# Picks and scatters of the first chunk moved out of the routing stage, and part of VectorE's work there given to GpSimd

**Trace summary.** The page is one execution under the profiler, slowest core; times in us unless marked ns, Lnnn a source line. Parts: engine busy times, 40 slices in busy tenths (PEclk is TensorE's granted clock), DMA queues, the critical chain, the costliest instruction groups (busy, mean ns, idle before and its releaser), DMA issues.

```text
span 1097.1 us, 26346 instructions
## 1 busy us (share of the span) xinstructions
PE 1029.4 (94%) x8255; PEld 564.8 (51%) x8255; DVE 940.6 (86%) x1369; ACT 873.2 (80%) x1629; POOL 587.7 (54%) x624
## 2 busy tenths in 40 slices
PE   3489999997999999979999999999999999999998
PEld 2267777775778888723333333333333333333333
DVE  6868876565877888799999999999999999999992
ACT  4456666666777777639999999999999999999997
POOL 0557777704433334234647565765666475657446
PEclk9689999998999999959999999999999999999999
DMA  9124556555776666414444444444444444344421
GB/s 262 34 86 146 200 208 232 188 172 181 207 198 184 181 183 186 116 50 102 112 113 101 111 101 96 110 115 107 100 110 115 102 109 108 95 99 115 100 59 41
DMA packets 128281, 143.68 MB, mean 131 GB/s; under 512 B 17248, under 2 KB 82208, under 8 KB 128160
## 3 DMA queue, kind: packets, MB, share of 16 engines
q1 hardware_dynamic: 119968, 125.34, 43.4%
q0 software_dynamic: 8192, 16.79, 5.0%
HBM read 64.46 MB, written 43.55 MB: 98 GB/s over the span
## 4 chain that ended last, share of the span: by engine, by line
PE 54%; ACT 2%; DVE 1%; issue 0%; DVEq 0%
PE ps_out L558 26%; PE ps_t L540 23%; PE ps_s L530 2%; PE ps_t L521 2%; ACT oT L614 1%; DVE maxima L655 1%; ACT probs L632 0%; DVE attn L682 0%; DVE recip L678 0%; DVE total L317 0%; DVEq L219 0%; DVE shift L665 0%; DVEq L653 0%
## 5 line engine op out<-in xcount | busy, mean ns | idle before, releaser
L655 DVE TENSOR_REDUCE maxima<-ps_s 128x2 fp32r<-128x1024 f32 x512 | 587.4, 1214 | 12.3 <-PE ps_s L530 12.3
L632 ACT ACTIVATE probs<-ps_t 128x512 f32<-128x512 f32 x1024 | 538.5, 600 | 50.6 <-PE ps_t L540 31.7
L540 PE MATMUL ps_t<-q_stack,k_stack 32*128 32x512 f32 x1024 | 330.1, 497 | 0.5 <-ACT probs L632 0.5
L558 PE MATMUL ps_out<-probs,v_one 128*18 128x256 f32 x4096 | 321.7, 387 | 5.1 <-ACT oT L614 2.1
L540 PEld LDWEIGHTS ps_t<-q_stack,k_stack 32*128 32x128 f32 x1024 | 153.0, 182 | 227.6 <-ACT probs L632 129.3
L530 PE MATMUL ps_s<-k_stack,q_stack 32*128 32x512 f32 x1024 | 260.9, 506 | 7.6 <-DVE maxima L655 5.2
L1122 POOL DMA_INDIRECT slots_dram<-xn,slot_in x128 | 136.5, 1066 | 83.7 <-issue 40.9
L1613 POOL TENSOR_TENSOR t_w<-tile_w_raw,t_w 128x768 fp32r<-128x768 f32 x39 | 72.6, 1862 | 149.6 <-ACT t_w L1709 149.6
L429 POOL DMA_INDIRECT routed<-routed_dram,slot_tile x128 | 122.0, 953 | 36.6 <-issue 34.4
L558 PEld LDWEIGHTS ps_out<-probs,v_one 128*18 128x18 f32 x4096 | 69.2, 96 | 130.1 <-ACT probs L632 76.9
L473 POOL TENSOR_TENSOR attn<-turned,recip 128x256 f32<-128x256 f32 x31 | 19.9, 641 | 186.4 <-DVE recip L671 186.4
(11 more groups left out here) (173 smaller groups left out, 1492.5 us busy)
## 6 DMA issues: line engine op xcount, KB each, us to landing
k_stack<-k_terms SPq DMA_DIRECT2D x64, 256.0 KB, 3.8
q_stack<-q_terms SPq DMA_DIRECT2D x64, 256.0 KB, 4.5
tile_w_raw<-experts_dram SPq DMA_DIRECT2D x39, 384.0 KB, 3.3
tile_xt<-slots_dram SPq DMA_DIRECT2D x39, 256.0 KB, 3.8
routed_dram<-y_out SPq DMA_DIRECT2D x39, 256.0 KB, 3.4
xn<-x_dram SPq DMA_DIRECT2D x16, 256.0 KB, 5.3
scale_of<-scale_dram SPq DMA_DIRECT2D x16, 256.0 KB, 4.7
s_res<-x_dram SPq DMA_DIRECT2D x16, 256.0 KB, 3.1
```

The lines of the kernel that those rows point to most:

```text
L540: pe.matmul(ps_t[:, at, :], k_stack[rows, g, m * P:(m + 1) * P], q_stack[rows, g, :], start=True, stop=True, tile_position=(j * ROWS, 0)). ...
L558: mm = pe.matmul(ps_out[j * ROWS:j * ROWS + 2 * PAIR_ROWS, cols], v_one[:, par, m, g * GROUP + j, c0:c0 + 2 * PAIR_ROWS], probs[:, m, j, c ...
L632: act.activation(probs[:, m, j, :], ps_t[:, at, :], ACT.Exp).then_inc(t_freed, 1)
L655: dve.tensor_reduce(maxima[:, par, j * NB + n:(j + 1) * NB + n + 1:NB], ps_s[:, at], AX_X, ALU.max).then_inc(s_freed, 1)
```

**Timings so far.**

| | before |
|---|---|
| median of 3 runs (lowest to highest) | 1099.83 us (1099.49 to 1102.78) |
| the profiled execution's own time | 1098.98 us |
| its span | 1097.1 us |
| busy: TensorE, VectorE, ScalarE, GpSimd | 94%, 86%, 80%, 54% |
| scatters (128) busy on GpSimd | 136.5 us |
| routing block, shared block | 0 to about 60 us, about 60 to about 256 us |

**Task.**

```python
xn = _layernorm(x, axis=-1)
# attention: layernorm again, q, k, v, softmax over 512 keys in each batch
x = x + attention(xn, ...) + ffn(xn, ...)

def ffn(x, ...):
    shared = sum(_ffn(xf, sw1[i], sw2[i], sw3[i]) for i in range(2))
    logits = xf @ router_w.T + expert_bias
    rw, sel = jax.lax.top_k(logits, 2)
    rw = softmax(rw)
    # each token gets the rw-weighted sum of its two experts' _ffn, plus shared

def _ffn(x, w1, w2, w3):
    return silu(x @ w1.T) * (x @ w3.T) @ w2.T
```

**Modification.** The routing block no longer picks chunk 0 and no longer scatters. VectorE normalises one tile in four instead of two, GpSimd one; GpSimd also makes the low part of the shared weights (`split_shared`), after chunk 2. The old logits are read after batch 2 of a chunk instead of batch 1. In the shared block chunk 0 is picked in units 0, 1, 2 and 4, and the picks of chunks 1 to 3 start four units (one round) later; all 128 scatters are issued in the shared block.

```diff
@@ route_block, gpsimd
-            picker["scatter"](pool, 0, EARLY)
+            def normalise(n):
+                pool.wait_ge(coef_step, (n // CHUNK + 1) * COEF)
+                t = n * NB + 1
+                pool.tensor_scalar(xn[:, t, :], xn[:, t, :], coef[:, 1, t:t + 1], coef[:, 2, t:t + 1],
+                                   ALU.mult, ALU.add).then_inc(normed[2], 1)
+            def split_shared():
+                pool.wait_ge(shared_hi_ready, 1)
+                pool.tensor_tensor(shared_w[:, 0, 1], shared_raw[:, :, :], shared_w[:, 0, 0].bitcast(F32), ALU.subtract)
+            for c in range(CHUNKS):
+                for j in range(CHUNK):
+                    normalise(c * CHUNK + j)
+                if c == CHUNKS - 2:
+                    split_shared()
@@ route_block, tensor
-                for part in normed:
-                    pe.wait_ge(part, (n + 1) * NB // 2)
+                for part, tiles in zip(normed, (1, 2, 1)):
+                    pe.wait_ge(part, (n + 1) * tiles)
...
-                    if c == 1:
-                        pe.wait_ge(consts, 1)
-                        picker["count_before"](pe, 0)
@@ route_block, vector
-                for t in range(n * NB, n * NB + NB // 2):
-                    dve.tensor_scalar(...)
+                t = n * NB
+                dve.tensor_scalar(...)
...
-                    if j == 1 and c >= 2:
+                    if j == 2 and c >= 2:
                         read_logits(c - 2)
-                    if (c, j) == (2, 1):
-                        picker["begin_vector"](dve)
-                        dve.wait_ge(consts, 1)
-                        dve.wait_ge(logits_read, 1)
-                        for part in range(PARTS - 1):
-                            pick(dve, 0, part)
-                    if (c, j) == (2, 2):
-                        pick(dve, 0, PARTS - 1)
...
             second_variance()
-            split_shared()
             second_scale()
@@ shared_block
-    FIRST_UNIT = 0
+    FIRST_UNIT = UNITS
+    FIRST_PARTS = {0: (0, 1), 1: (2, 3), 2: (4, 5, 6), 4: (7,)}
@@ while_vector
+            if n == -1 and u == 0:
+                begin_vector(dve)
+            for part in FIRST_PARTS.get(n * UNITS + u, ()):
+                pick(dve, 0, part)
             unit = n * UNITS + u - FIRST_UNIT
             if 0 <= unit < PICK_UNITS:
                 pick(dve, 1 + unit // PARTS, unit % PARTS)
@@ while_tensor
+            if n == 0 and u == 3:
+                count_before(pe, 0)
@@ scatter
-            picker["scatter"](pool, EARLY, TOP_K * TB)
+            picker["scatter"](pool, 0, TOP_K * TB)
```

More of the change, by code:

```diff
@@ L39 @@
 TOP_K = 2
-EARLY = 14
 BANKS = 3
@@ L751, in route_block @@
         coef_step = sem("coef_step")
-        normed = [sem("normed_dve"), sem("normed_act")]
+        normed = [sem("normed_dve"), sem("normed_act"), sem("normed_pool")]
         turned = sem("r_turned")
@@ L939, in normalise @@
                 dve.wait_ge(coef_step, (n // CHUNK + 1) * COEF)
-                for t in range(n * NB, n * NB + NB // 2):
-                    dve.tensor_scalar(xn[:, t, :], xn[:, t, :], coef[:, 1, t:t + 1], coef[:, 2, t:t + 1],
-                                      ALU.mult, ALU.add).then_inc(normed[0], 1)
+                t = n * NB
+                dve.tensor_scalar(xn[:, t, :], xn[:, t, :], coef[:, 1, t:t + 1], coef[:, 2, t:t + 1],
+                                  ALU.mult, ALU.add).then_inc(normed[0], 1)
             def read_logitsT(c):
@@ L958, in read_logits @@
                 dve.tensor_tensor(dst, src, bias, ALU.add).then_inc(logits_read, 1)
[L960 to L964, removed]
             for c in range(CHUNKS):
@@ L1157, in shared_block @@
         (sel1, sel2, upto, slot1, slot2, m1, m2, slot_no1, slot_no2, region, ps_place, step, placed,
-         scattered, by_token, by_expert, pick, count_before) = (picker[k] for k in (
+         scattered, by_token, by_expert, pick, count_before, begin_vector) = (picker[k] for k in (
             "sel1", "sel2", "upto", "slot1", "slot2", "m1", "m2", "slot_no1", "slot_no2", "region",
-            "ps_place", "step", "placed", "scattered", "by_token", "by_expert", "pick", "count_before"))
+            "ps_place", "step", "placed", "scattered", "by_token", "by_expert", "pick", "count_before",
+            "begin_vector"))
         count, tiles, tiles_upto, slots_over, moved_by = (sb(name, [P, E]) for name in (
```

**Forecast.** The prediction took GpSimd's serial scatter queue, through SyncE's wait for its end, to bound the kernel: 251 minus 236 is 15 us slower, perhaps 1 us less, so 1099.8 + 14.2 = 1114 us, range 1105 to 1119.

**Effect.** New time over old: 1.0167, so slower.

| | before | after |
|---|---|---|
| median of the runs on the chip | 1099.66 us (4 runs, 1098.49 to 1102.78) | 1118.24 us (4 runs, 1116.37 to 1119.97) |
| ratio to before | | 1.0167 (1.0151 to 1.0184) |
| profiled execution, its span | 1098.98, 1097.1 us | 1116.37, 1114.5 us |
| shared block's first matmul | 60.3 us | 51.2 us |
| first and last scatter start | 35.5, 220.6 us | 69.5, 248.6 us |

The kernel became 18.6 us slower. Routing did become 9.1 us shorter; the price is paid some 190 us later.

The account below looks back on a forecast made before the run.

Parts of the forecast that it names:

- Routing becomes 10 us shorter: Routing, set by VectorE's instruction stream: the shared stage was to start near 50 us, 10 us sooner.
- The batch of statistics: VectorE in routing: one 1.05 us batch was to fill the wait for the old logits.
- The next chunk's 1 us: Routing: the later chunk was to gain another 1 us in the same way.
- The first slots are known 19 us into the shared block: Shared stage: first list of slots ready 19 us in, at about 69 us, its picks falling into the first two rounds.
- 127 steps of 1.41 us: GpSimd's serial scatter queue: from 69 us, last start at 248 us, with end and landing about 251 us.
- The first tile's load is issued near 251 us and not at 236: SyncE needs all scatters before loading the first expert tile: that load moves 15 us later.
- The extra picks cost the shared block's first rounds 2.5 us: VectorE's picks in the first rounds: 2.5 us off routing's 10 us in the 1092 us case; faster had chance 0.08.
- The sum, 15 less perhaps 1 us: Whole kernel: 251 minus 236 is 15 us slower, perhaps 1 us less: 1099.8 + 14.2 = 1114 us.
- perhaps 1 us less as scatters run closer together: Scatter queue: closer scatters while the other engines stand were to take perhaps 1 us off the 15 us loss.
- the tail behind the late `zT`: Shared stage's end: VectorE stands behind the late scale, and the whole tail of the stage follows the load's 15 us delay.
- The 10 us won in routing end in front of this wait: Shared stage: routing's 10 us were to be lost before the wait for the scale behind SyncE's load.
- 12 us of slack: End of the scatter queue: slack of about 12 us was to become a wait of SyncE and VectorE.

**Why the prediction was right.**

The main cause of the outcome: GpSimd's 128 scatters, the indirect DMAs that write the tokens into their experts' slots, are one serial queue, and moving the first list of slots and the 14 early scatters into the shared block let that queue end 28 us later (last start 248.6 instead of 220.6 us). SyncE waits for all of them in round 15 of the shared block, ahead of loading the first two routed tiles, and stood there 22.4 us. The load of the last batch's scale is issued behind that; VectorE waited 23.1 us for it before it could make `zT` (the scaled tokens from which q, k and v are projected), and TensorE 22.9 us for `zT`. With that wait and the two tiles' loads moved to the end of SyncE's order, and nothing else changed, the kernel took 1102.2 us instead of 1118.2. With the first chunk's picks put back into routing and all scatters left in the shared block, the queue started 11.0 us sooner and ended 10.4 us sooner, and the kernel took 1107.5 us.

Point by point, as the prediction had them:

- Routing becomes 10 us shorter, the third chunk's normalising starting at 30.8 us. It came at 31.36 us, and the shared block began at 51.2 instead of 60.3 us: 9.1 us. The batch of statistics was expected to fill the wait for the old logits. That wait did not become shorter, 2.93 us where it had been 2.12: VectorE reached it at nearly the same time (24.65 against 24.56 us), as its normalising ahead of it takes 1.17 us instead of 2.14, and the logits were read at 27.58 us and not at 26.68. The batch was still work taken from behind the wait. The next chunk's 1 us is there (9.97 us between the two stretches instead of 11.07).
- The first slots are known 19 us into the shared block, at about 69 us. Measured: 18.3 us in, at 69.5 us. That this is within 0.5 us is in part luck: the block began 1.2 us later than forecast and the list took 0.7 us less.
- 127 steps of 1.41 us. Measured: 179.1 us / 127 = 1.41 us.
- The first tile's load is issued near 251 us and not at 236. Measured: 251.7 us, 15.6 us later, and the last `zT` 15.8 us later.
- The extra picks cost the shared block's first rounds 2.5 us. The `zT` of round 14, ahead of the wait, came 6.8 us sooner than before (226.4 against 233.2 us) with a start 9.1 us sooner: 2.3 us.
- The sum, 15 less perhaps 1 us, was mis-sized: 1114 us against 1118.2 measured, inside the range of 1105 to 1119, but by 0.8 us only. Two parts of the difference are seen. The step "perhaps 1 us less as scatters run closer together" brought nothing: the last nine starts are 1.27 us apart, but the mean of the whole queue is still 1.41 us, which was the figure used. And the tail behind the late `zT` was taken as unchanged: the routed block's first expert matmul is 17.8 us later (276.2 against 258.4), 2.0 us more than `zT`. TensorE had stood 22.9 us, and began that tail at 1.2 GHz (granted clock 0.50 from 261.8 to 265.8 us; before, 1.00 from 246 to 250 us): the two matmuls of the batch's first projection took 2.08 us together, where the same two took 1.12 us before. The rest lies within the spread of the runs: the profiled one after took 1116.4 us, the median is 1118.2.
- "The 10 us won in routing end in front of this wait" holds for the other engines only: `zT` of round 14 came 6.8 us sooner, and the time won was spent waiting. It does not hold for the queue. Once the queue sets the end, whatever brings its first scatter forward counts: with only the picks and scatters moved, and VectorE keeping the second tile and the low part of the shared weights and reading the logits a batch sooner, the shared block began 2.9 us later and the kernel took 1120.8 us instead of 1118.2. Routing's gain is in the queue's start; it was outweighed, since that start moved 34 us back in all.

The `zT` of round 14, after and before:

```profile
226.41 0.68 DVE L1272 TENSOR_TENSOR zT<-xnT,scale_of 128x512 f32<-128x512 f32 x1
...
233.23 0.68 DVE L1272 TENSOR_TENSOR zT<-xnT,scale_of 128x512 f32<-128x512 f32 x1
```

Windows of the kernel after: 23 us of waiting, the tail, and the routed block's first 25 us; then the first 4 us of the tail, after and before. The columns are the window, its length, busy us of PE, PEld (TensorE's weight loads), DVE, ACT and POOL with their instructions, the granted clock, the DMA share and GB/s.

```profile
238.00:261.00 23.00, 0.87 (x3) 0.39 (x3) 0.00 (x0) 0.31 (x1) 8.86 (x10) 0.60 0.41 120
261.00:273.00 12.00, 8.66 (x29) 5.07 (x29) 3.37 (x5) 4.72 (x7) 0.00 (x0) 0.77 0.47 176
273.00:298.00 25.00, 20.28 (x86) 15.49 (x87) 16.41 (x21) 15.88 (x26) 18.91 (x11) 0.86 0.47 137
...
261.80:265.80 4.00, 4.00 (x7) 2.12 (x8) 1.20 (x2) 1.21 (x2) 0.00 (x0) 0.50 0.49 185
...
246.00:250.00 4.00, 3.82 (x11) 1.91 (x12) 1.25 (x2) 1.90 (x3) 0.00 (x0) 1.00 0.90 316
```

In the first window VectorE does nothing and GpSimd 8.9 us of scatters. The granted clock is 0.60 there on the mean, 0.77 in the whole tail and 0.50 at the tail's start.

**What to carry to other kernels.**

An engine at 54% busy can hold the longest chain of a stage. Here GpSimd's queue of 128 scatters had 12 us of slack, which is read from its last landing against the first thing that waits for it, not from its busy share; work that fed its start was moved 34 us later to save 9 us on another engine. Before moving the head of such a queue, add its full length to the new start and look who waits for its end. And a wait for a far result belongs at the end of an in-order queue: behind SyncE's wait stood a load of one row of scales that had nothing to do with the scatters, and moving the wait and the tile loads behind it gave back 16.0 of the 18.6 us. Such a move does not remove the wait: here TensorE then stood 11.4 us at the end of the block instead.

**What the runs showed of the hardware.**

While VectorE, ScalarE and TensorE stood, every scatter took 0.97 us and 0.30 us of gap, 1.27 us in all. While they worked most were as short, 73 of the 119 that started before 238 us taking 1.0 us at most, but the others took up to 1.61 us; with these and the one gap of 3.09 us the mean step of the whole queue is 1.41 us. Two parts of the timeline of the kernel after show a long one and a short one:

```profile
101.52 1.42 POOL L1120 DMA_INDIRECT slots_dram<-xn,slot_in  x1 [0.30 <-issue]
...
247.36 0.97 POOL L1120 DMA_INDIRECT slots_dram<-xn,slot_in  x1 [0.30 <-issue]
```

The Trainium skill, "GPSIMD Engine Reference", section Key points, says that GpSimd shares its SBUF interfaces with VectorE and is in contention with some of VectorE's instructions. The traces are in line with it, but the DMA engines were less busy in the idle stretch too (a share of 0.16 from 239.7 to 249.6 us against 0.56 from 100 to 150 us), so that VectorE is the cause was not shown.

In all five kernels GpSimd stood once ahead of the 114th scatter that it issued in the shared block: 3.1 us, and 5.3 us in the one with the picks put back. What it stood for is not shown; it came at the same place in the program and not at the same time.

GpSimd normalises a 128x128 tile in 0.46 us (four in 1.85 us), and it made the shared weights' low part in 3.48 us where VectorE had taken 1.70 us.
